# Graph-attention stack on eight cores: contiguous weight and input loads, vectors spread on chip, 1/std applied after the products, leaky ReLU in place in PSUM, and a new order on every engine

## The chip, the cores and the metric

One Trainium2 chip (trn2), all 8 cores. Each core works on its own 8 of the 64 graphs and the cores exchange nothing. The metric is the device time in microseconds of the slowest core, the median of several executions. The kernel before takes 140.1 us (three executions, 139.55 to 141.63).

## The reference

Each graph has 128 nodes with 256 features and a 128x128 adjacency matrix. Four attention layers follow each other; each takes `h = relu(layernorm(x))` and adds its result to `x`.

```
h = max(layernorm(x), 0); x += L0(adj, h)   # GAT, 4 heads of 128, elu, then a second GAT (heads summed, W2)
h = max(layernorm(x), 0); x += L1(h, adj)   # scores = (hW'+b) attn (hW'+b)^T, masked softmax, elu
h = max(layernorm(x), 0); x += L2(h, adj)   # leaky(e_src + e_dst), softmax, only the 16 largest weights, elu
h = max(layernorm(x), 0); x += L3(h, adj)   # leaky(s1 + s2), softmax, elu
layernorm(x) = (x - mean) / sqrt(var + 1e-5)
gat: xl = x @ W;  e = leaky_relu(asrc[:, :, None] + adst[:, None, :], 0.2), masked; softmax; attn @ xl + bias
```

## The kernel before, in words

**Tiling.** One tile is one graph: 128 nodes on the 128 partitions, 256 features along the free dimension. Graph `u` is half `g = u % 2` of pair `p = u // 2`. Everything stays in SBUF; only x, adj and the weights are loaded (L280, L283) and 8 results of 128 KB stored (L305).

**Layers and names.** The letters are the attention stages: the first GAT layer (names ending in `0`, four heads), `B` (the second GAT layer), `C`, `D` and `E` (layers L1, L2, L3). The residual before layer norm number `k` is `res[k]`. For each graph and each `k`: DVE `statistics` (L1377), `mean_and_variance` (L1382), `variance_and_eps` (L1387), `negative_mean` (L1392); POOL `reciprocal_std` (`rstd = (var+eps)^-0.5`, L351) and `normalise` (`norm = (x - mean) * rstd`, L358); PE turns `norm` into PSUM (`turn_norm`, L605); ACT copies it with ReLU (`relu_copy`, L985) as the rounded high part of `hT`, DVE takes the rest as the low part (`low_h`, L1438). Products with weights are three passes of float32r matmuls (high x high, high x low, low x high), issued by `mm`, L507. All weights are split in the same way, W1 in one piece (`weights_high(1)`, `w1_low`).

**Scores.** `scores0` and `scores` put a mask plus one score per row into a PSUM bank. ACT `scaled` (L1020, L993 for the four heads) writes `relu((1-s)/s * (z + bias))` to SBUF, DVE `leaky_and_maximum` (L1413, a fused custom operation with its accumulator read) makes from that and the bank the negated leaky ReLU and its maximum, ACT `exponentials` (L1028, L1001) reads it from SBUF. The scale `(1-s)/s` is folded into the score columns: `scale_cols1` and the factors of `columns` (L1306: 16 dot products of weight rows with a vector).

**What sets the order.** Every engine runs a list written out by hand, one call for each step, with semaphores between engines; each PE step also names the step after which its PSUM bank is free, and the table `BANK` says which of 8 banks it takes. So an engine runs strictly in its list's order. SyncE (SP) issues all loads in one queue, in program order: `b1` and the 8 vectors in `rows` are broadcast from DRAM to all 128 partitions:

```
load(b1_s[:, :, 0:HALF_HID], b1.rearrange("(a t n) -> a t n", a=1, t=2).to_broadcast([P, 2, HALF_HID]), "b1_in")
load(rows_s[:, :, :], rows.rearrange("(a r) n -> a r n", a=1).to_broadcast([P, ROWS, DIM]), "rows_in")
```

PE starts with 13 matmuls on ones (`warm_up`).

## Time and profile before

| what | value |
|---|---|
| median of the executions | 140.1 us (139.55 to 141.63) |
| span of the profiled execution, core 6, the slowest of 8 | 138.4 us |
| spans of the 8 cores in it | 135.3 to 138.4 us |
| PE, DVE, ACT, POOL busy | 119.6, 107.7, 97.5, 85.8 us |
| bytes moved by DMA on this core | 7.00 MB |

The span runs from the first to the last instruction of a core. The profile gives no second time for the profiled execution; its span is 1.7 us below the median of the executions, and lies below the lowest of them, 139.55, by 1.2 us. Busy time of PE is matmul time as modelled, with overlaps counted once; an engine's busy share says how full its own queue is, not whether it sets the end.

### The profile page before, as it was taken

The page shows a single profiled execution, that of the slowest core. Times are in us where ns is not written, and L with a number is a line of the kernel's source. Part 1 is how long each engine was busy: PE and PEld are TensorE (multiplying, and loading weights), DVE is VectorE, ACT ScalarE, POOL GpSimd, SP SyncE. Part 2 cuts the span into 40 slices and gives each one's busy share as a digit, 9 for nine tenths or more (in the row PEclk, how much of TensorE's full clock was granted, in tenths as well). Part 3 has the DMA queues.
Part 4 walks back from the last instruction along what each step waited for, and adds up shares of the span by engine and source line. Part 5 has one row for each costly group of instructions (what it writes and reads, how often), then busy time and mean ns, then how long its engine had stood idle before and what let it go on. Part 6 is the DMA issues. An engine that isn't in the chain of part 4 may idle for free.

```text
span 138.4 us, 3018 instructions; the slowest of 8 cores (135.3 to 138.4 us)
## 1 busy us (share of the span) xinstructions
PE 119.6 (86%) x829; PEld 106.4 (77%) x829; DVE 107.7 (78%) x491; ACT 97.5 (70%) x342; POOL 85.8 (62%) x120
## 2 busy tenths in 40 slices
PE   6949999649999799999999999988988897897940
PEld 5639989529999687999999999988968673595620
DVE  1358479198899998996888759598999999987342
ACT  3032148635899849889916865777898899999990
POOL 3504207083780568898499597659876649995270
PEclk9985699986999999999999999999999999999996
DMA  3999887100000000000000000000000000011113
GB/s 85 209 319 255 245 314 214 32 2 0 2 0 5 2 0 0 0 7 0 0 0 5 0 2 7 0 0 0 0 0 5 2 0 2 0 38 43 38 62 127
DMA packets 6815, 7.00 MB, mean 51 GB/s; under 512 B 784, under 2 KB 6416, under 8 KB 6672
## 3 DMA queue, kind: packets, MB, share of 16 engines
q1 hardware_dynamic: 6384, 6.82, 17.0%
q8 instruction: 7, 0.11, 0.3%
q10 hardware_dynamic: 416, 0.01, 0.2%
q14 instruction: 8, 0.07, 0.1%
HBM read 5.77 MB, written 1.05 MB: 49 GB/s over the span
## 4 chain that ended last, share of the span: by engine, by line
PE 33%; DVE 21%; POOL 13%; SPq 10%; DMA 9%; ACT 6%; issue 5%; ACTq 1%; DVEq 0%; POOLq 0%
PE ps L507 26%; DMA res<-in_x 9%; SPq L283 8%; POOL res L386 6%; DVE scratch L1306 5%; POOL norm L358 4%; POOL rstd L351 3%; DVE work L1413 2%; ACT work L1055 2%; DVE res L1521 2%; DVE work L1294 2%; PE ps L693 1%; DVE split L1438 1%; PE ps L605 1%; PE ps L593 1%
## 5 line engine op out<-in xcount | busy, mean ns | idle before, releaser
L507 PE MATMUL ps<-w_s,split 128*128 128x258 f32 (+1 forms) x288 | 43.6, 301 | 1.0 <-DVE split L1438 0.5
L507 PEld LDWEIGHTS ps<-w_s,split 128*128 128x128 f32 x288 | 38.4, 198 | 2.6 <-issue 2.2
L351 POOL TENSOR_TENSOR rstd<-vare,minus_half 128x1 f32<-128x1 f32 x32 | 19.6, 620 | 18.6 <-DVE vare L1387 18.4
L386 POOL TENSOR_TENSOR res<-res,work 128x256 f32<-128x256 f32 x24 | 17.8, 744 | 9.4 <-ACT work L1055 9.3
L358 POOL TENSOR_SCALAR norm<-res,nmean,rstd 128x256 f32<-128x256 f32 x32 | 19.4, 611 | 0.8
L507 PE MATMUL ps<-val,work 128*128 128x256 f32 x64 | 19.4, 394 | 0.6 <-DVE val L1294 0.4
L1377 DVE BATCH_NORM_STATS2 stats<-res 128x6 f32<-128x256 f32 x32 | 12.9, 416 | 5.9 <-DMA res<-in_x 5.7
L365 POOL TENSOR_TENSOR work<-work,rden 128x512 f32<-128x512 f32 x8 | 8.4, 1052 | 13.3 <-DVE rden L1425 13.3
L1521 DVE SCALAR_TENSOR_TENSOR res<-work,res 128x256 f32<-128x256 f32 x24 | 11.9, 506 | 4.4 <-POOL res L386 3.2
L1413 DVE CUSTOM_DVE_ANT_0 work<-ps,work 128x128 f32<-128x128 f32 x56 | 13.7, 281 | 1.9 <-ACT work L1020 1.3
L1001 ACT ACTIVATE work<-work,nmax 128x128 f32<-128x128 f32 x32 | 12.4, 395 | 1.5 <-DVE nmax L1413 1.4
L377 POOL TENSOR_TENSOR split<-work,split 128x512 fp32r<-128x512 f32 x8 | 10.5, 1318 | 3.8 <-DVE split L1452 3.8
L1055 ACT ACTIVATE work<-ps,rden 128x256 f32<-128x256 f32 x24 | 11.3, 483 | 0.6 <-PE ps L507 0.4
L1438 DVE SCALAR_TENSOR_TENSOR split<-ps,split 128x256 fp32r<-128x256 f32 x24 | 9.8, 412 | 2.3 <-ACT split L985 2.2
L507 PEld LDWEIGHTS ps<-val,work 128*128 128x128 f32 x64 | 9.8, 190 | 2.0 <-issue 1.5
L1062 ACT ACTIVATE work<-ps,rden 128x256 f32<-128x256 f32 x24 | 11.2, 489 | 0.0
L605 PE MATMUL ps<-ident,norm 128*128 128x128 f32 x48 | 9.4, 293 | 2.0 <-POOL norm L358 1.7
L1028 ACT ACTIVATE work<-work,nmax 128x128 f32<-128x128 f32 x24 | 9.6, 402 | 1.6 <-DVE nmax L1413 1.6
L993 ACT ACTIVATE work<-ps,work 128x128 f32<-128x128 f32 x32 | 8.8, 384 | 2.5 <-PE ps L632 2.5
L693 PE MATMUL ps<-ident,work 128*128 128x128 f32 x32 | 8.5, 282 | 2.1 <-DVE work L1512 1.1
L985 ACT ACTIVATE split<-ps 128x256 fp32r<-128x256 f32 x24 | 9.1, 386 | 1.3 <-PE ps L605 1.3
L1306 DVE CUSTOM_DVE_ANT_0 scratch<-w_in,rows_s 128x256 f32<-128x256 f32 x16 | 9.7, 651 | 0.0
(98 smaller groups left out, 286.1 us busy)
## 6 DMA issues: line engine op xcount, KB each, us to landing
res<-in_x SPq DMA_DIRECT2D x4, 256.0 KB, 8.5
w_in<-in_w SPq DMA_DIRECT2D x2, 512.0 KB, 9.0
rows_s<-in_rows SPq DMA_DIRECT2D x1, 1024.0 KB, 12.7
out<-res SPq DMA_DIRECT2D x8, 128.0 KB, 1.8
w1t_in<-in_w1t SPq DMA_DIRECT2D x1, 512.0 KB, 7.2
adj_s<-in_adj SPq DMA_DIRECT2D x1, 512.0 KB, 8.6
w_in<-in_w SPq DMA_DIRECT2D x2, 256.0 KB, 12.6
b_s<-in_b SPq DMA_DIRECT2D x1, 256.0 KB, 11.4
```

The lines of the kernel that those rows point to most:

```text
L351: nc.gpsimd.tensor_tensor(rstd[:, p, g:g + 1], vare[:, p, g:g + 1], minus_half[:, :], ALU.pow)\
L358: nc.gpsimd.tensor_scalar(norm[:, p, g, :], res[k][:, p, g, :], nmean[:, p, g:g + 1], rstd[:, p, g:g + 1], ALU.add, ALU.mult).then_inc(sem ...
L386: nc.gpsimd.tensor_tensor(res[k + 1][:, p, g, :], res[k][:, p, g, :], pos(p, g), ALU.add)\
L507: return nc.tensor.matmul(out_, lhsT, rhs, start=start, stop=stop)
L1001: ins = nc.scalar.activation(attn0(g, p)[:, h, :], attn0(g, p)[:, h, :], ACT.Exp, scale=-1.0, bias=nmax0[:, p, g, h:h + 1], accum_out=den0 ...
L1055: nc.scalar.activation(pos(p, g), bank(f"o{X}", u)[:, 0:DIM], ACT.Relu, scale=rden[:, p, g:g + 1])\
L1062: nc.scalar.activation(elu(p, g), bank(f"o{X}", u)[:, 0:DIM], ACT.Exp, scale=rden[:, p, g:g + 1])\
L1306: return nc.vector.tensor_tensor_reduce(scratch, w, v, factor, 0.0, ALU.mult, ALU.add, into)\
L1377: nc.vector.bn_stats(stats[:, p, g, :], res[k][:, p, g, :]).then_inc(sem(f"stat{k}"), 1)
L1413: return nc.vector.tensor_tensor_reduce(out_, z, out_, -slope, LARGEST, ALU.add, ALU.min, largest)
L1438: nc.vector.scalar_tensor_tensor(out=hT[:, p, LOW, :, mine], in0=chunks(bank(f"tr{k}", u)[:, 0:DIM]), scalar=0.0, in1=hT[:, p, HIGH, :, mi ...
L1521: nc.vector.scalar_tensor_tensor(out=new, in0=elu(p, g), scalar=1.0, in1=new, op0=ALU.min, op1=ALU.add)\
```

## The change

1. The host hands over every array in the layout of its tile (`by_chunk`, `by_pair`, `by_half`), so that each partition reads one run of 2 KB or more, where most loads had several of 512 B or 1 KB; W2, W3 and W4 come with two empty columns. No arithmetic is moved to the host.
2. W1 and W1^T are loaded, rounded and used in halves, adj in halves; the order of the loads is new.
3. The vectors are no longer broadcast by DMA. One load on ACT's queue brings them as columns (128x28); `spread` (five times four PE transposes) turns them into rows in PSUM, and ACT `copy_rows` copies them out.
4. `normalise` is on DVE: `max(x - mean, 0)` without 1/std for layer norms 0, 2 and 3 (the ReLU commutes with a positive factor), and with 1/std for layer norm 1. 1/std is applied behind the products: in `bias_values0` and in `copy_values`. `negative_mean` is gone, the ReLU of `relu_copy` too.
5. ACT writes the leaky ReLU (Prelu) of the scores in place in the PSUM bank, DVE takes the negated maximum from there with one reduction, ACT's exponential reads the bank. The bank is thus held until the exponential is done. `scale_cols1` is gone.
6. The lists of all engines and the bank table are new.

```
-    "warm": (7,), "cf0": (1,), "cf1": (3,), "t1": (2,), "c": (6,), "m": (7,), "w2s": (5,), "tr1": (7, 6, 0, 5),
+    "warm": (0,),
+    "tr0": (1, 1, 3, 3, 0, 5, 6, 5),
...
+            def load_w1(half):
+                load(w1_in[:, half, :, :], w1[:, half, :, :], f"w1_in{half}")
...
-            load(b1_s[:, :, 0:HALF_HID], b1.rearrange("(a t n) -> a t n", a=1, t=2).to_broadcast([P, 2, HALF_HID]), "b1_in")
...
-            load(rows_s[:, :, :], rows.rearrange("(a r) n -> a r n", a=1).to_broadcast([P, ROWS, DIM]), "rows_in")
...
-            def normalise(k, u):
-                p, g = where(u)
-                pool.wait_ge(*done(f"pow{k}", u))
-                pool.wait_ge(*done(f"nm{k}", u))
-                nc.gpsimd.tensor_scalar(norm[:, p, g, :], res[k][:, p, g, :], nmean[:, p, g:g + 1],
-                                        rstd[:, p, g:g + 1], ALU.add, ALU.mult).then_inc(sem(f"norm{k}"), 1)
...
+            def spread(i, after=None):
+
+                bank_free(after)
+                if i == 0:
+                    pe.wait_ge(*done("ident", 0))
+                    pe.wait_ge(sem("columns_in"), 16)
+                for c in range(VECTOR_CHUNKS):
+                    ins = nc.tensor.matmul(cols(bank("row", i), c), vector_columns(i, c).to_broadcast([P, P]), ident[:, :],
+                                           start=True, stop=True, is_transpose=True)
+                ins.then_inc(sem("row"), 1)
...
-                once(pe, u, "w1l", f"coefl{half}")
+                once(pe, u, f"w1l{half}", f"coefl{half}")
...
+            act.dma_start(columns_s[:, :], columns_in).then_inc(sem("columns_in"), 16)
...
+            def copy_rows(i):
+
+                act.wait_ge(*done("row", i))
+                if i == B1:
+                    nc.scalar.activation(b1_s[:, :, 0:HALF_HID], chunks(bank("row", i)), ACT.Copy, bias=1.0).then_inc(sem("rows"), 1)
+                else:
+                    nc.scalar.activation(flat2(rows_s[:, i, :, :]), bank("row", i), ACT.Copy).then_inc(sem("rows"), 1)
...
-                nc.scalar.activation(prob(p, g), bank(f"z{X}", u)[:, 0:NODES], ACT.Relu,
-                                     scale=rise(SLOPE[X]), bias=val[:, p, g, ROW[X]:ROW[X] + 1]).then_inc(sem(f"az{X}"), 1)
+                z = bank(f"z{X}", u)[:, 0:NODES]
+                nc.scalar.activation(z, z, ACT.Prelu, bias=val[:, p, g, ROW[X]:ROW[X] + 1], alpha=SLOPE[X])\
+                    .then_inc(sem(f"az{X}"), 1)
...
-                src, sign = (bank("sC", u)[:, 0:NODES], 1.0) if X == "C" else (prob(p, g), -1.0)
+                z = bank("sC" if X == "C" else f"z{X}", u)[:, 0:NODES]
...
-                nc.scalar.activation(val[:, p, g, :], bank(f"w{X}", u)[:, 0:DIM + 2], ACT.Copy).then_inc(sem(f"wc{X}"), 1)
+                act.wait_ge(*done(f"pow{LAYER[X]}", u))
+                nc.scalar.activation(val[:, p, g, :], bank(f"w{X}", u)[:, 0:DIM + 2], ACT.Identity,
+                                     scale=rstd[:, p, g:g + 1]).then_inc(sem(f"wc{X}"), 1)
...
+            def normalise(k, u):
+
+                p, g = where(u)
+                dve.wait_ge(*done(f"aggr{k}", u))
+                if k == 1:
+                    dve.wait_ge(*done("pow1", u))
+                    nc.vector.tensor_scalar(norm[:, p, g, :], res[k][:, p, g, :], mv[:, p, g, 0:1], rstd[:, p, g:g + 1],
+                                            ALU.subtract, ALU.mult).then_inc(sem("norm1"), 1)
+                else:
+                    nc.vector.tensor_scalar(norm[:, p, g, :], res[k][:, p, g, :], mv[:, p, g, 0:1], 0.0,
+                                            ALU.subtract, ALU.max).then_inc(sem(f"norm{k}"), 1)
...
-                tt(val0(g, p)[:, half, :], bank(name, u)[:, 0:HALF], b1_s[:, half, :], ALU.add).then_inc(sem(("xbl", "xbr")[half]), 1)
+                dve.wait_ge(*done("pow0", u))
+                nc.vector.scalar_tensor_tensor(out=val0(g, p)[:, half, :], in0=bank(name, u)[:, 0:HALF], scalar=rstd[:, p, g:g + 1],
+                                               in1=b1_s[:, half, :], op0=ALU.mult, op1=ALU.add).then_inc(sem(("xbl", "xbr")[half]), 1)
...
-                leaky_and_maximum(prob(p, g), bank(f"z{X}", u)[:, 0:NODES], SLOPE[X], nmax[:, p, g:g + 1])\
-                    .then_inc(sem(f"mx{X}"), 1)
+                nc.vector.tensor_reduce(nmax[:, p, g:g + 1], bank(f"z{X}", u)[:, 0:NODES], AX.X, ALU.max, negate=True)\
+                    .then_inc(sem(f"mx{X}"), 1)
```

How the lists move, at three places. First the queue of SP behind its first load (the first x), before: `res0` is x (a pair of graphs), `w1_in` W1, `w1t_in` its transpose, `adj_s` adj, `b_s` the first bias, `rows_s` the eight vectors.

```order
L283 DMA w1_in<-in_w1 128x2x512
L283 DMA w1t_in<-in_w1t 128x4x256
L280 DMA res0<-in_x 128x2x256
L283 DMA adj_s<-in_adj 128x8x128
L283 DMA b1_s<-in_b1 128x2x256
L283 DMA wl_in<-in_wl 128x2x256
L283 DMA alt_in<-in_alt 128x2x256
L283 DMA wlt_in<-in_wlt 128x2x256
L280 DMA res0<-in_x 128x2x256
L283 DMA w2_in<-in_w2 128x4x256
L283 DMA rows_s<-in_rows 128x2048
L280 DMA res0<-in_x 128x2x256
```

And the same queue with the change, from the first to the fourth x.

```order
L282 DMA res0<-in_x 128x512
L282 DMA w1_in<-in_w1 128x512
L282 DMA w1t_in<-in_w1t 128x512
L282 DMA w1_in<-in_w1 128x512
L282 DMA w1t_in<-in_w1t 128x512
L282 DMA res0<-in_x 128x512
L282 DMA adj_s<-in_adj 128x512
L282 DMA res0<-in_x 128x512
L282 DMA wl_in<-in_wl 128x512
L282 DMA alt_in<-in_alt 128x512
L282 DMA res0<-in_x 128x512
```

The two broadcasts are gone, and the fourth load of x stands in the eleventh place, behind three earlier x and seven other pieces of 256 KB, where it had everything but W3 and W4 ahead of it.

Second, PE from the end of its warm-up to its first products with W1 (`w1_s` with 260 columns), before:

```order
L605 MATMUL ps<-ident,norm 128x128 [waits norm0,constants]
L605 MATMUL ps<-ident,norm 128x128
L507 MATMUL ps<-cols1_s,w1t_in 128x2 [waits w1t_in,cols1]
L507 MATMUL ps<-cols1_s,w1t_in 128x2 x3
L605 MATMUL ps<-ident,norm 128x128 [waits norm0]
L605 MATMUL ps<-ident,norm 128x128
L507 MATMUL ps<-cols1_s,w1t_in 128x2 x4
L507 MATMUL ps<-w1_s,split 128x260 [waits lo0,scores_low,w1l]
L507 MATMUL ps<-w1_s,split 128x260 x5
```

With the change (`columns_s` transposed is a `spread`, `columns_s,w1t_in` the score columns):

```order
L509 MATMUL ps<-ident,columns_s 128x128 [waits columns_in,constants]
L509 MATMUL ps<-ident,columns_s 128x128 x3
L478 MATMUL ps<-columns_s,w1t_in 128x2 [waits w1t_in0,columns_in]
L478 MATMUL ps<-columns_s,w1t_in 128x2 x3
L585 MATMUL ps<-ident,norm 128x128 [waits norm0,lo0]
L585 MATMUL ps<-ident,norm 128x128
L478 MATMUL ps<-columns_s,w1t_in 128x2 [waits w1t_in1,columns_in,rows]
L478 MATMUL ps<-columns_s,w1t_in 128x2 x3
L478 MATMUL ps<-w1_s,split 128x260 [waits scores_low,lo0,w1_rest]
L478 MATMUL ps<-w1_s,split 128x260 x5
```

The first products with W1 stand again behind both halves of the score columns; one spread is put ahead of them and one between the first two graphs.

Third, POOL (GpSimd) in the last third of the program, before, with `rstd` the power, `norm` the normalisation and `res` a residual sum:

```order
L386 TENSOR_TENSOR res0<-res1,work 128x256
L351 TENSOR_TENSOR rstd<-vare,minus_half 128x1
L386 TENSOR_TENSOR res0<-res1,work 128x256
L358 TENSOR_SCALAR norm<-res1,nmean,rstd 128x256
L351 TENSOR_TENSOR rstd<-vare,minus_half 128x1
L386 TENSOR_TENSOR res1<-res0,work 128x256
L358 TENSOR_SCALAR norm<-res0,nmean,rstd 128x256
L351 TENSOR_TENSOR rstd<-vare,minus_half 128x1 x2
L358 TENSOR_SCALAR norm<-res0,nmean,rstd 128x256
L358 TENSOR_SCALAR norm<-res1,nmean,rstd 128x256
L386 TENSOR_TENSOR res1<-res0,work 128x256 x2
```

And the matching stretch with the change:

```order
L389 TENSOR_TENSOR res1<-res0,work 128x256
L389 TENSOR_TENSOR res0<-res1,work 128x256
L363 TENSOR_TENSOR rstd<-vare,minus_half 128x1
L389 TENSOR_TENSOR res0<-res1,work 128x256
L389 TENSOR_TENSOR res1<-res0,work 128x256
L363 TENSOR_TENSOR rstd<-vare,minus_half 128x1 x2
L389 TENSOR_TENSOR res1<-res0,work 128x256
L363 TENSOR_TENSOR rstd<-vare,minus_half 128x1
L389 TENSOR_TENSOR res1<-res0,work 128x256 x2
L363 TENSOR_TENSOR rstd<-vare,minus_half 128x1
L389 TENSOR_TENSOR res0<-res1,work 128x256 x2
```

The `norm` steps are off POOL; what is left alternates between powers and residual sums. On DVE each graph's norm now stands behind its statistics and, in most places, ahead of its `variance_and_eps`, which is what POOL's power waits for.

## Rows read from the trace of the kernel before

**Rows 1.** The page: engines, DMA rate in 40 slices of 3.46 us, chain by line.

```profile
PE 119.6 (86%) x829; PEld 106.4 (77%) x829; DVE 107.7 (78%) x491; ACT 97.5 (70%) x342; POOL 85.8 (62%) x120
...
GB/s 85 209 319 255 245 314 214 32 2 0 2 0 5 2 0 0 0 7 0 0 0 5 0 2 7 0 0 0 0 0 5 2 0 2 0 38 43 38 62 127
...
PE ps L507 26%; DMA res<-in_x 9%; SPq L283 8%; POOL res L386 6%; DVE scratch L1306 5%; POOL norm L358 4%; POOL rstd L351 3%; DVE work L1413 2%; ACT work L1055 2%; DVE res L1521 2%; DVE work L1294 2%; PE ps L693 1%; DVE split L1438 1%; PE ps L605 1%; PE ps L593 1%
```

**Rows 2.** Windows: start:end us, length, busy us (instructions) of each engine, clock, DMA share, GB/s.

```profile
0.00:12.50 12.50, 9.30 (x33) 7.62 (x33) 5.27 (x28) 3.17 (x5) 3.69 (x14) 0.88 0.85 220
12.50:29.40 16.90, 13.85 (x88) 12.99 (x88) 10.86 (x51) 7.83 (x30) 5.86 (x10) 0.89 0.60 181
29.40:52.50 23.10, 21.20 (x163) 19.79 (x163) 22.13 (x98) 18.15 (x65) 13.33 (x13) 0.93 0.01 1
52.50:90.00 37.50, 37.43 (x301) 35.64 (x302) 30.10 (x130) 28.04 (x100) 30.25 (x37) 1.00 0.01 2
90.00:106.00 16.00, 14.55 (x106) 12.86 (x105) 15.36 (x74) 13.50 (x47) 13.02 (x20) 1.00 0.00 1
106.00:122.50 16.50, 13.94 (x85) 10.54 (x86) 15.87 (x83) 14.89 (x55) 12.09 (x21) 1.00 0.00 1
122.50:138.40 15.90, 9.32 (x59) 6.92 (x57) 8.10 (x34) 11.91 (x45) 7.54 (x11) 0.92 0.20 67
```

**Rows 3.** Timeline of PE's start: start us, length us, what, idle before it.

```profile
9.16 1.53 PE L507 MATMUL ps<-cols_s,w1t_in 128*128 128x2 f32 x8 [1.99 <-DMA w1t_in<-in_w1t]
...
12.58 4.81 PE L507 MATMUL ps<-w_s,split 128*128 128x260 f32 x24
```

**Rows 4.** The chain in order of time, the fourth x: start us, us.

```profile
14.54 12.69 DMA res<-in_x
```

**Rows 5.** Waits of DVE and PE: us in total, times, longest us.

```profile
DVE stats L1377 <- DMA res<-in_x: 5.7, 2, 3.2
...
PE ps L641 <- POOL work L365: 3.1, 1, 3.1
```

**Rows 6.** Groups by form: count, busy us, mean ns, idle before them.

```profile
L1413 DVE CUSTOM_DVE_ANT_0 work<-ps,work 128x128 f32<-128x128 f32 x56 | 13.7, 281 | 1.9 <-ACT work L1020 1.3 <-ACT work L993 0.4
...
L1055 ACT ACTIVATE work<-ps,rden 128x256 f32<-128x256 f32 x24 | 11.3, 483 | 0.6 <-PE ps L507 0.4
...
L1028 ACT ACTIVATE work<-work,nmax 128x128 f32<-128x128 f32 x24 | 9.6, 402 | 1.6 <-DVE nmax L1413 1.6
...
L1040 ACT ACTIVATE val<-ps 128x258 f32<-128x258 f32 x16 | 6.3, 395 | 1.1 <-PE ps L507 1.1
...
L1431 DVE SCALAR_TENSOR_TENSOR work<-work,ps 128x512 f32<-128x512 f32 x8 | 5.4, 680 | 1.1 <-ACT work L1015 1.0
...
L1413 DVE DVE_READ_ACCUMULATOR2_ANT nmax<- 128x1 f32 x56 | 4.5, 81 | 0.0
...
L1392 DVE TENSOR_SCALAR nmean<-mv 128x1 f32<-128x1 f32 x32 | 4.3, 144 | 0.2
...
L1028 ACT ACTIVATE work<-ps,nmax 128x128 f32<-128x128 f32 x8 | 2.9, 367 | 2.4 <-DVE nmax L1476 2.3
...
L1400 DVE TENSOR_SCALAR masks<-adj_s 128x256 bf16<-128x256 int32 x4 | 1.1, 287 | 0.0
```

**Rows 7.** Timeline: the last graph's norm before layer E.

```profile
123.96 0.43 DVE L1377 BATCH_NORM_STATS2 stats<-res 128x6 f32<-128x256 f32 x1
...
124.93 0.66 POOL L351 TENSOR_TENSOR rstd<-vare,minus_half 128x1 f32<-128x1 f32 x1 [0.41 <-DVE vare L1387]
...
125.69 0.55 POOL L358 TENSOR_SCALAR norm<-res,nmean,rstd 128x256 f32<-128x256 f32 x1
...
126.39 0.41 PE L605 MATMUL ps<-ident,norm 128*128 128x128 f32 x2 [0.70 <-POOL norm L358]
```

**Rows 8.** Timeline near 89 us: a DVE step beside a POOL step.

```profile
89.19 1.27 POOL L371 TENSOR_TENSOR split<-hT_whole,split 128x512 fp32r<-128x512 f32 x1
...
89.26 1.48 DVE L1521 SCALAR_TENSOR_TENSOR res<-work,res 128x256 f32<-128x256 f32 x1 [0.75 <-POOL res L386]
```

More of the change, by code:

```diff
@@ L992, in scaled0 @@
                 for h in range(HEADS):
[L993 to L994 removed]
+                    ins = nc.scalar.activation(cols(bank("z", u), h), cols(bank("z", u), h), ACT.Prelu,
+                                               bias=score(val0(g, p), 1, h), alpha=SLOPE_L0)
                 ins.then_inc(sem("az"), 1)
```

1475 lines of the change are left out of this document (731 added, 744 removed), and 31 rows, old and new, of the table BANK.

## Prediction

> **What bounds the kernel now.** I first looked at the spans of the cores: they lie within 3 us and no die stands apart, so the slowest core's page speaks for all. The page [rows 1] shows no engine full over the whole span: PE is busy 86%, the highest. Its row of DMA rates shows the transfers only in the first eight slices of 3.46 us, and its chain of waits by line carries 9% on the load of x, 8% on SyncE's issues, and 4% and 3% on POOL's normalisation and power, beside 26% on PE. So there are stages with different limits, and the windows [rows 2] are the view to work from. The reader is to see four things there. (a) To 12.5 us little runs. (b) From 12.5 to 29.4 nothing is full: DVE 10.86 of 16.9 us. From 29.4 to 52.5 DVE is full, 22.13 of 23.1 us. (c) From 52.5 to 90 PE is full, 37.43 of 37.5 us. (d) From 90 to 122.5 DVE is full again, 15.36 + 15.87 = 31.2 of 32.5 us, with POOL at 25.1 beside it; after that all engines have gaps. The timeline [rows 3] dates the start of real work: score columns at 9.16, behind a wait for W1^T; first products at 12.58. The chain in order of time [rows 4] shows why (b) is slack: the fourth x is issued at 14.54 and takes 12.69 us, to 27.23. The waits [rows 5] give the price: DVE waits 5.7 us for x, once for 3.2 us (the other is the first x), and the longest wait of PE, 3.1 us, is for an attention weight step of POOL that stood behind it.
>
> **The change part by part.** I sum against the profiled execution, span 138.4 us, and carry the difference to the median of 140.1 us, that is, I take the 1.7 us between them as unchanged.
>
> *Loads.* Gone are 1.31 MB of broadcasts (1024 + 256 KB) of about 5.8 MB read and landed. By the rates [rows 1] the queue had moved 0.29, 1.02, 2.12 and 3.01 MB at the ends of the first four slices. With the change the fourth x is the eleventh piece of 262 KB, 2.88 MB in all, so at the old rates it passes at 13.3 us; the old landing was up to 3 us later than such a count, so 13.3 to 17 us in place of 27.2. That is 10 us of margin, so whether 2 KB runs raise the rate doesn't matter for the sum: if the rate stays at today's, the broadcasts and the order alone do it. Both halves of W1 and W1^T with the first x are the same 1.31 MB at the head of the queue as before. PE's list has both halves of the score columns ahead of the first products, so only half of them starts early: the second starts near today's 9.16 and takes 1.53 us [rows 3], and the first products start at about 11.0, 1.6 us earlier. A rule of the Trainium skill speaks against the halves (DMA: Bandwidth & Descriptors, section Bandwidth): transfers should be batched to 1 MiB or more, with a fixed cost of about 2 us for each; by it the two further pieces would cost up to 4 us if they were served one by one. In this case's row of rates [rows 1] the first four slices moved 3.01 MB in pieces of 256 and 512 KB, more than one piece in each slice of 3.46 us, so pieces overlap, and the sum leaves this out.
>
> *Front (to 52.5 us).* DVE needed 10.86 + 22.13 = 33.0 us of work in the 40 us from 12.5 [rows 2]. Changes on DVE here: eight norms come. The trace has no such operation on DVE; the nearest row is the mask conversion of the same 256 columns from SBUF to SBUF, 287 ns [rows 6]; POOL's own took 0.55 [rows 7], which is the upper end. I take 0.30: +2.4 us. Eight negative means of 0.144 go: -1.2. The maxima of four heads were four fused steps, 13.7 / 56 = 0.24 us each, 0.98 a graph, with a read each; now one pass over 512 columns, for which the nearest row is 0.68 (the 512-column step from PSUM): -0.30 x 8 = -2.4. Together -1.2; the other end is with norms at 0.55, +0.8. I take nothing. The bias step gets a scale from SBUF and keeps its two streams: nothing. So 33.0 us remain, from 11.0 on. At the share of the window that has no loads in it, 22.13 / 23.1 = 0.96, that takes 34.4 us, to 45.4: 7.1 us gained. At the old pace less only the 3.2 us wait (36.8 us) it is 47.8: 4.7 gained. I take 7.1, since the 0.96 is the row of just this work without loads. PE must follow: 251 matmuls of these windows, at the 37.43 / 301 = 0.124 us that a matmul takes where PE is full, are 31.2 us, and 20 spread transposes, two in 0.41 us [rows 7], are at most 4.1 more: 35.3, to 46.3. That is near DVE's time, and if the spreads' cover is gone they cost 1 us. ACT gets five copies of 512 columns, at most twice the 0.483 of a 256-column one, 4.8 us, and loses one; it is busy only 3.17 + 7.83 us in the first 29.4, so they hide.
>
> *Middle.* PE is full with the same products: nothing.
>
> *Scores.* The leaky ReLU in PSUM has no row; the two forms of the exponential bound it: 402 ns from SBUF, 367 from PSUM [rows 6]. The exponential itself moves to the second form, -0.035. An accumulator read of 0.081 goes off each single-head maximum. The value copy gets a scale from SBUF: the nearest pair is 395 without and 483 with one, +0.09. These edits are worth -0.1 to +0.1 us a graph and layer on a path; I take nothing, and only count the reads in DVE's load below.
>
> *Late (from 90 us).* Rows 7 are the last graph's norm: statistics begin at 123.96, the power starts at 124.93 and takes 0.66, the norm starts at 125.69 and takes 0.55, PE starts at 126.39; 2.43 us. With the change the norm needs only mean: 0.97 + 0.30 + 0.15 of hop = 1.4, so 1.0 us less in layer norms 2 and 3; layer norm 1 keeps its power. The power then stands beside the products (the value copy waits for it), and its cover is the turn, two copies and six products. More than latency goes: POOL's queue carried power and norm, 3% and 4% of the chain [rows 1], 4.2 + 5.5 = 9.7 us, nearly all here. What takes their place is DVE, already full to 122.5. About 18 of its norms fall there: 18 x (0.30 - 0.144) = +2.8; some 14 accumulator reads go: -1.1; together +1.7. So the late part gives between -9.7 + 1.7 = -8.0 (all of POOL's share goes) and +1.7 (DVE hides none of it). I take half of POOL's share, since DVE shares the path there: -4.8 + 1.7 = -3.1.
>
> **Sum:** -7.1 - 3.1 = -10.2: span 128.2, median 140.1 - 10.2 = 129.9 us.
>
> **The rivals.**
> *POOL's whole share goes (faster still).* For it: DVE's last norm no longer waits and POOL's residual sums come on time; against it: 31.2 of 32.5 us on DVE. 140.1 - 7.1 - 8.0 = 125.0.
> *Front only.* DVE takes the norms exactly where it is full, and the late part gives +1.7: 140.1 - 7.1 + 1.7 = 134.7.
> *Banks.* The PSUM bank of the scores is now held through the exponential, about 0.40 us longer, and PE's waits name exponentials where they named maxima. If no other of the eight banks is free in each of the 24 single-head cases, PE, full in the middle, loses 24 x 0.40 = 9.6: 129.9 + 9.6 = 139.5, no change. Against it: PE's longest wait now is not for a bank [rows 5], and a bank held longer hurts only where all eight are taken.
> *Slower: DVE's norms queue behind POOL.* At 89.26 a residual sum of DVE took 1.48 us, with a POOL step of 1.27 begun at 89.19 [rows 8], and it ended with it; so some DVE steps stand still while POOL works. If each of the 24 norms of layers 1 to 3 waits out a power of 0.66, that is +15.8, with the +1.7 and no late gain: 140.1 - 7.1 + 17.5 = 150.5. From about 8 of the 24 on (5.3 + 1.7) the front's gain is eaten. The Trainium skill (SBUF — State Buffer, section Who interferes with whom) has this as a rule: DVE steps with two SBUF inputs, or single-input ones in a two-port mode, and POOL steps exclude each other for a whole instruction; the new norm is of the second kind. By that rule, rows 8 agree. Against the price: POOL loses 32 norms, and a stall needs POOL at work just then.
> *That it doesn't do what it says:* the long runs may leave the rate as it is. The sum doesn't use a higher one.
>
> **How the numbers follow.** Forecast 0.46; all of POOL's share 0.20 (125.0); front only 0.20 (134.7); banks 0.09 (139.5); slower 0.05 (150.5). The first three are faster by over 2% (below 137.3), about what a measurement of this kernel can tell: 0.86; within 2%: 0.09; slower: 0.05. The bounds of the terms give 140.1 - 7.1 - 8.0 = 125.0 and 140.1 - 4.7 + 1.7 = 137.1; I widen the low end by the 1 us that faster long runs may bring at the start: 124.0 to 137.1.
>
> **What would show it right or wrong.** Right: DVE's first statistics of the fourth pair before 18 us; first products with W1 near 11; no DVE wait for x over 1 us; DVE near 0.96 from there; PE full from about 45 us; norm rows near 0.30 us on DVE, and the span from statistics to the turn near 1.4. Wrong: first products still at 12.5 (the ordering of ACT or DVE takes it); a mean norm above 0.6 us, or POOL steps under most long DVE steps (the port); PE waits for exponentials in the middle (banks); the late stretch as long as now, 48 us, with DVE full (front only). The forecast fails most easily in the front's 0.96, which new orders may not reach, and in the half taken of POOL's share.

## The result, and the profile after

The changed kernel takes **142.3 us** (142.01 to 142.76, four executions) against 140.7 for the kernel before on the same chip: ratio 1.012, 95% interval 1.007 to 1.018. The forecast was 129.9 us, range 124.0 to 137.1. The profiled execution took 142.76 us, its slowest core 141.0; the other seven lie between 138.5 and 139.7. Now and then an execution of any of these kernels falls into a slower state at a lower clock, and the ratios here and below leave such executions out, while medians and ranges in us have all of them.

The page of that core, to be read beside [rows 1]:

```profile
span 141.0 us, 2960 instructions; the slowest of 8 cores (138.5 to 141.0 us)
...
PE 125.4 (89%) x848; PEld 109.9 (78%) x848; DVE 113.5 (81%) x411; ACT 99.9 (71%) x347; POOL 66.1 (47%) x88
...
PEclk9975799999996589999999999999999999999996
...
GB/s 69 231 275 228 337 138 0 2 0 0 5 0 0 0 0 5 0 0 2 0 7 0 0 2 0 5 0 2 0 5 0 0 2 0 5 40 37 74 0 149
```

The loads end about two slices earlier, POOL is 20 us less busy, and yet PE and DVE are each 6 us busier. The windows show where the time went. The same cuts as [rows 2], of the changed kernel (columns: start and end, length, busy us and matmuls of PE, weight loads, busy us of DVE, ACT, POOL, granted clock, DMA):

```profile
12.50:29.40 16.90, 16.36 (x117) 15.40 (x117) 15.30 (x60) 11.11 (x44) 5.88 (x8) 0.90 0.39 129
29.40:52.50 23.10, 19.62 (x128) 17.28 (x127) 19.96 (x47) 15.44 (x53) 12.69 (x10) 0.85 0.00 1
52.50:90.00 37.50, 37.19 (x288) 34.28 (x286) 30.44 (x104) 24.85 (x91) 19.20 (x22) 1.00 0.01 2
```

and four coarser stretches, in the same columns, of the kernel before:

```profile
0.00:30.00 30.00, 23.73 (x125) 21.21 (x126) 16.72 (x81) 11.00 (x35) 10.10 (x23) 0.89 0.69 193
30.00:60.00 30.00, 28.12 (x220) 26.18 (x219) 28.49 (x120) 25.29 (x89) 19.44 (x17) 0.94 0.01 2
60.00:90.00 30.00, 29.93 (x242) 28.65 (x241) 23.15 (x104) 20.91 (x76) 23.59 (x32) 1.00 0.01 2
90.00:138.40 48.40, 37.81 (x248) 30.32 (x247) 39.33 (x189) 40.31 (x143) 32.65 (x50) 0.97 0.07 23
```

and of the changed kernel:

```profile
0.00:30.00 30.00, 26.62 (x160) 24.29 (x160) 20.75 (x85) 15.87 (x54) 8.33 (x19) 0.89 0.53 150
30.00:60.00 30.00, 26.48 (x182) 23.66 (x181) 24.56 (x59) 22.34 (x81) 16.61 (x13) 0.89 0.00 1
60.00:90.00 30.00, 29.74 (x227) 27.30 (x227) 25.24 (x91) 17.35 (x60) 15.28 (x18) 1.00 0.01 2
90.00:141.00 51.00, 42.56 (x286) 34.64 (x284) 42.98 (x181) 44.37 (x155) 25.84 (x38) 0.98 0.06 22
```

Count matmuls (the changed kernel has 19 more in all, 20 of them spreads). At 30 us it is 35 ahead. Between 30 and 60 it does 182 where the old one did 220, and the lead is gone. Behind 90 us it has 286 matmuls in 51.0 us and the old one 248 in 48.4, which is not the same work. To compare like with like, cut both kernels where 500 and where 286 matmuls are left to do (a matmul that lies across a cut is counted on both sides). Before:

```profile
0.00:58.50 58.50, 50.35 (x329) 45.90 (x330) 43.84 (x195) 34.79 (x119) 28.04 (x39) 0.91 0.36 100
58.50:85.20 26.70, 26.63 (x217) 25.40 (x215) 21.43 (x97) 18.62 (x68) 21.52 (x28) 1.00 0.01 2
85.20:138.40 53.20, 42.61 (x289) 35.06 (x287) 42.41 (x201) 44.09 (x159) 36.22 (x55) 0.98 0.06 21
```

and with the change:

```profile
0.00:61.20 61.20, 54.30 (x349) 49.15 (x350) 46.32 (x144) 39.09 (x137) 25.71 (x33) 0.89 0.26 74
61.20:89.60 28.40, 28.14 (x216) 25.72 (x215) 23.83 (x87) 16.28 (x55) 14.24 (x18) 1.00 0.01 2
89.60:141.00 51.40, 42.96 (x288) 35.01 (x286) 43.38 (x182) 44.56 (x155) 26.10 (x39) 0.98 0.06 22
```

On the slowest cores the front is 2.7 us longer, the middle 1.7 us longer and the late part 1.8 us shorter; on the other seven the first cut lies at 57.9 to 60.0 us where it lay at 55.3 to 58.6. So the late part did get faster; the front's lead was won by 30 us and lost before 60. The timelines of the changed kernel show how (columns: start, duration, engine, line, operation, tiles, count, and in brackets a wait ahead of it). First PE:

```profile
38.82 1.23 PE L478 MATMUL ps<-w_s,split 128*128 128x258 f32 x9
41.23 0.44 PE L585 MATMUL ps<-ident,norm 128*128 128x128 f32 x2 [1.17 <-DVE work L1423]
42.17 0.44 PE L585 MATMUL ps<-ident,norm 128*128 128x128 f32 x2 [0.51 <-ACT work L986]
42.45 2.84 PE L478 MATMUL ps<-t_s,wl_in 128*128 128x256 f32 x8
45.86 2.94 PE L478 MATMUL ps<-w_s,split 128*128 128x260 f32 x12 [0.57 <-DVE split L1289]
```

DVE of the changed kernel, just ahead of that stretch and in it:

```profile
32.63 1.87 DVE L1298 CUSTOM_DVE_ANT_0 scratch<-w_in,rows_s 128x256 f32<-128x256 f32 x1
34.43 0.41 DVE L1298 CUSTOM_DVE_ANT_0 scratch<-w_in,rows_s 128x256 f32<-128x256 f32 x1
...
37.04 1.49 DVE L1298 CUSTOM_DVE_ANT_0 scratch<-w_in,rows_s 128x256 f32<-128x256 f32 x1
38.45 1.52 DVE L1298 CUSTOM_DVE_ANT_0 scratch<-w_in,rows_s 128x256 f32<-128x256 f32 x1
...
40.50 0.67 DVE L1423 SCALAR_TENSOR_TENSOR work<-work,ps 128x512 f32<-128x512 f32 x1
41.10 1.18 DVE L1298 CUSTOM_DVE_ANT_0 scratch<-w_in,rows_s 128x256 f32<-128x256 f32 x1
```

and POOL beside it:

```profile
31.82 2.39 POOL L355 TENSOR_TENSOR w_s<-w_in,w_s 128x1032 fp32r<-128x1032 f32 x1
36.86 2.83 POOL L382 TENSOR_TENSOR split<-work,split 128x512 fp32r<-128x512 f32 x2 [2.64 <-DVE split L1442]
40.72 1.28 POOL L355 TENSOR_TENSOR w_s<-w_in,w_s 128x516 fp32r<-128x516 f32 x1 [1.03 <-ACT w_s L928]
```

L1298 is a dot product of `columns`. A dot takes 0.41 us, but each one that starts beside a long POOL step ends about 0.3 us behind that step: five of the eight from 32 to 45 us take 7.5 us together instead of 2.1. Behind them stands `elu0(2)` (L1423), whose bank the turn of graph 6 needs, and PE waits 1.17 us for it. On this core the granted clock then falls to half until 50 us, so twelve products take 2.94 us; on cores 1 and 3 to 7 it doesn't (1.00 from 24 to 60 us), and they have gaps too (5.0 us in these 36 us) and only 197 or 198 matmuls from 30 to 60. So the gaps are common to all cores. That the clock makes the 1.3 to 2.5 us by which the slowest core is behind the others is likely, but no run shows it.

### The profile page after: what moved, and what is told of

It is laid out like the page before. It is cut to its first block, busy times and chain, and to the rows that moved or that the text cites. A ratio compares the mean times of both kernels' runs of the same rounds, so it can differ in the third digit from the quotient of the medians.

```text
span 141.0 us, 2960 instructions; the slowest of 8 cores (138.5 to 141.0 us)
## 1 busy us (share of the span) xinstructions
PE 125.4 (89%) x848; PEld 109.9 (78%) x848; DVE 113.5 (81%) x411; ACT 99.9 (71%) x347; POOL 66.1 (47%) x88
## 4 chain that ended last, share of the span: by engine, by line
PE 40%; DVE 39%; issue 7%; ACT 6%; DMA 4%; POOL 2%; DVEq 1%; ACTq 0%
PE ps L478 31%; DVE res L1511 5%; DVE stats L1363 4%; DVE norm L1384 4%; DMA res<-in_x 4%; DVE scratch L1298 4%; DVE split L1289 3%; PE ps L621 2%; DVE nmax L1460 2%; PE ps L585 2%; DVE work L1405 2%; DVE mv L1368 1%; DVE work L1490 1%; DVE nmax L1411 1%; ACT work L1042 1%
## 5 line engine op out<-in xcount | busy, mean ns | idle before, releaser
L478 PE MATMUL ps<-w_s,split 128*128 128x258 f32 (+1 forms) x288 | 46.7, 308 | 1.8 <-DVE split L1289 1.1
L478 PEld LDWEIGHTS ps<-w_s,split 128*128 128x128 f32 x288 | 40.1, 203 | 4.4 <-DVE split L1289 3.0
L363 POOL TENSOR_TENSOR rstd<-vare,minus_half 128x1 f32<-128x1 f32 x32 | 18.5, 590 | 28.4 <-DVE vare L1373 28.4
L1014 ACT ACTIVATE work<-ps,nmax 128x128 f32<-128x128 f32 x32 | 12.0, 382 | 4.4 <-DVE nmax L1460 2.9
L1511 DVE SCALAR_TENSOR_TENSOR res<-work,res 128x256 f32<-128x256 f32 x24 | 11.4, 486 | 2.7 <-ACT work L1049 1.6
L1042 ACT ACTIVATE work<-ps,rden 128x256 f32<-128x256 f32 x24 | 11.4, 488 | 1.1 <-PE ps L478 1.0
L585 PEld LDWEIGHTS ps<-ident,norm 128*128 128x128 f32 x48 | 5.6, 150 | 8.4 <-issue 3.8
L986 ACT ACTIVATE work<-ps,nmax 128x128 f32<-128x128 f32 x32 | 11.4, 403 | 0.7 <-DVE nmax L1411 0.7
L478 PEld LDWEIGHTS ps<-val,work 128*128 128x128 f32 x64 | 10.1, 189 | 1.8 <-ACT work L1020 1.0
L1298 DVE CUSTOM_DVE_ANT_0 scratch<-w_in,rows_s 128x256 f32<-128x256 f32 x16 | 11.4, 752 | 0.0
L1289 DVE TENSOR_TENSOR split<-ps,split 128x256 fp32r<-128x256 f32 x24 | 9.5, 412 | 1.9 <-ACT split L970 1.8
L1020 ACT ACTIVATE work<-ps 128x128 f32<-128x128 f32 x32 | 8.8, 305 | 2.0 <-PE ps L673 1.9
L978 ACT ACTIVATE ps<-ps,work 128x128 f32<-128x128 f32 x32 | 9.0, 372 | 1.4 <-PE ps L612 1.4
L928 ACT ACTIVATE w_s<-w_in 128x512 fp32r<-128x512 f32 (+2 forms) x5 | 3.6, 721 | 8.6 <-DMA w_in<-in_w 5.2
```

The costliest lines, as they stand in the source:

```text
L363: nc.gpsimd.tensor_tensor(rstd[:, p, g:g + 1], vare[:, p, g:g + 1], minus_half[:, :], ALU.pow)\
L478: return nc.tensor.matmul(out_, lhsT, rhs, start=start, stop=stop)
L585: ins = nc.tensor.transpose(cols(bank(f"tr{k}", u), c, P), norm[:, p, g, c * P:(c + 1) * P], ident[:, :])
L986: ins = nc.scalar.activation(attn0(g, p)[:, h, :], cols(bank("z", u), h), ACT.Exp, bias=nmax0[:, p, g, h:h + 1], accum_out=den0[:, p, g, h ...
L1014: nc.scalar.activation(prob(p, g), z, ACT.Exp, bias=nmax[:, p, g:g + 1], accum_out=den[:, p, g:g + 1])\
L1042: nc.scalar.activation(pos(p, g), bank(f"o{X}", u)[:, 0:DIM], ACT.Relu, scale=rden[:, p, g:g + 1])\
```

## Experiments

Ratios are to the kernel before on the same chip; the changed kernel's own is 1.012.

**1. Dots late.** In the changed kernel the steps of W3 and W4 move behind 55 us:

```
-            columns(3, 0)   columns(3, 1)   columns(4, 0)   columns(4, 1)     # DVE, from 32 us
+            ... maximum("B", 3)  columns(3, 0) ... residual_b(2)  columns(4, 1)
-            weights_low(3) ... weights_low(4)                                 # POOL, from 40 us
+            low_hid(6)  weights_low(3) ... low_hid(7)  weights_low(4)
```

> The changed kernel, with the eight dot products for W3 and W4 (DVE columns(3, .) and columns(4, .)), ACT's rounding of W3 and W4 and POOL's low parts of them moved behind about 55 us in their lists. Theory A (the lead of the front is lost between 33 and 50 us, because DVE's dot products stand still under POOL's steps, eight dots take 8.7 us there, and PE's turns and products wait behind them): PE has 65 to 75 matmuls in 40 to 50 us where it had 32 to 51, its gaps at 40 and 45 us go, and the time falls by 4 to 6 us, to 136 to 138. Rival (the work only moves; PE is full in the middle and DVE in the end, so nothing is won): 141 to 143.

142.2 us, ratio 1.010 (1.000 to 1.020): nothing. But PE's gaps from 24 to 60 us fell from 5.0 to 0.9 us, and it had 235 to 238 matmuls from 30 to 60. From 60 to 90 it then had only 188, with 4.5 us of gaps: ACT's rounding of W3 waited 1.55 us for the dots with `copy_weights0(6)` behind it, and `weights_low(3)` stood on POOL ahead of `low_h1(0)`, for which PE waited 1.2 us. Theory A was right about the stretch and wrong about the time.

**2. Fourth x early**, in the kernel before:

```
             load_x(2)
+            load_x(3)
             load(w2_in[:, :, 0:DIM], ...)
             load(rows_s[:, :, :], ... .to_broadcast([P, ROWS, DIM]), "rows_in")
-            load_x(3)
```

> The kernel before, with one edit: the load of the fourth x stands right behind the third, ahead of W2 and of the 1 MB broadcast of the vectors. Theory A (the late x did cost the front its time): DVE's wait of 3.2 us goes and the time falls by 4.7 to 7.1 us, to 133 to 136. Rival (the front had slack elsewhere: W2, the vectors or PE's order from 30 us on set the pace): 139 to 140.5, with the 3.2 us found again as idle time of PE or DVE between 28 and 60 us.

139.75 us, ratio 0.995 (0.991 to 0.998). DVE no longer waits for that x on any core, and it is worth 0.8 us, not 4.7 to 7.1: inside the rival's range.

**3. Normalisation on DVE**, in the kernel before, the rest of its lists untouched:

```
-            negative_mean(k, u)         # DVE, for k = 0, 2, 3
+            normalise(k, u)             # max(x - mean, 0)
-            normalise(k, u)             # POOL
```

> The kernel before, with only the normalisation changed: layer norms 0, 2 and 3 as max(x - mean, 0) on DVE in the place of the negative mean, 1/std applied in the bias step and in the value copy; layer norm 1 stays on POOL. Theory A (the step of the prediction): 1.0 us less from statistics to turn in each of two layers, POOL 13 us less busy, DVE 2.5 us more, time down 2 to 4 us, to 136 to 138.5. Rival (DVE is full in the front and in the end, so its added steps eat it): 140 to 142. Rival (DVE's steps stand under POOL's powers): mean norm above 0.6 us, 143 or more.

143.2 us, ratio 1.024 (1.015 to 1.033): slower. The norm takes 0.38 us in the mean (0.34 alone), the bias step with its scale 0.476 where it took 0.42. The window behind 90 us:

```profile
90.00:140.80 50.80, 39.19 (x254) 31.21 (x252) 42.60 (x189) 41.70 (x146) 25.49 (x36) 0.98 0.07 22
```

DVE has 3.3 us more there than the old kernel, and the stretch is 2.4 us longer, for 254 matmuls after 248. The total is as high as the second rival said, but its mark, a mean norm above 0.6 us, is not there. In this order the shorter chain from statistics to turn buys nothing.

**4. Leaky ReLU in PSUM**, in the kernel before, with every `after=("mx...", u)` of PE made `after=("ex...", u)` and one exponential of ACT a step earlier:

```
-                    ins = nc.scalar.activation(attn0(g, p)[:, h, :], cols(bank("z", u), h), ACT.Relu, scale=..., bias=...)
+                    ins = nc.scalar.activation(cols(bank("z", u), h), cols(bank("z", u), h), ACT.Prelu, bias=..., alpha=SLOPE_L0)
```

> The kernel before, with only the scores changed: leaky ReLU by ACT in place in PSUM, a plain maximum of DVE from there, the exponential from the bank, which is so held until the exponential is done (every PE step that waited for a maximum waits for the exponential; one exponential of ACT stands one step earlier in its list). Theory A: worth nothing in PE's time, DVE 4 us less busy, 139 to 141. Rival (banks): PE full in the middle waits 0.4 us more in each of up to 24 cases, 144 to 150, with PE's waits naming exponentials.

143.9 us, ratio 1.029 (1.021 to 1.037). PE waits for exponentials 1.9 to 2.8 us between 30 and 50 us, and 2.1 us once more later.

**5. Dots placed.** The changed kernel again, with the same steps where run 1 had gaps:

```
+            bias_values_b(3)  columns(3, 0)  columns(3, 1)
+            bias_values_c(0)  columns(4, 0) ... bias_values_c(1)  columns(4, 1)
```

> The changed kernel, with the eight dots again out of the stretch from 33 to 45 us, now where DVE and POOL have gaps in the run with late dots: W3's four behind bias_values_b(3) (about 56 us), its rounding behind scaled(B, 3), its low part behind low_hid(4); W4's four behind bias_values_c(0) and (1), its low part behind low_h1(3). In that run PE was 25 matmuls ahead at 60 us and 12 behind at 90, with 4.8 us of gaps between. Theory B (the front is worth its time, and only the places of these steps gave it back, first at 40, then at 63 to 77 us): gaps of PE under 1.5 us from 24 to 60 and under 2.5 us from 60 to 90, statistics(1, 5) at 77 to 79 us instead of 82, time 137 to 139. Rival (something else paces the stretch from 60 to 90, and the gaps come back under another name): statistics(1, 5) at 81 to 82 us, 141 to 142.5.

140.5 us, ratio 0.998 (0.994 to 1.003), gaps 0.6 to 1.1 us from 24 to 60 and 1.8 to 2.5 us from 60 to 90, `statistics(1, 5)` at 77.8. Theory B holds in each sign, with 1.5 us less gain than hoped for.

**6. Banks held**, the kernel before with its arithmetic untouched: only PE's waits change, and one exponential of ACT stands a step earlier, as in run 4.

```
-            attend0(2, after=("mx", 5))
+            attend0(2, after=("ex", 5))          # and 30 more
```

> The kernel before with its arithmetic untouched: only every PE step that took a score bank over after its maximum now waits for the exponential (one exponential of ACT stands one step earlier). Theory B (the 3.5 us of the leaky ReLU in PSUM are the banks): PE waits for exponentials at the same three places of the first layer, 2 to 3 us in all, time up by 2 to 4 us, to 142.5 to 144.5. Rival (the cost was ACT's or DVE's new operations, or the late fourth x of that run): 140 to 141.

145.4 us, ratio 1.035 (1.025 to 1.044), above the forecast of Theory B: the held banks alone cost as much as the whole scores edit of run 4 (1.029). Whether its new operations give 0.6% back can't be told, as the two intervals overlap. PE's waits (us in total, times, longest), with rows that are not in [rows 5] at all:

```profile
PE ps L507 <- ACT work L1001: 2.8, 3, 1.3
PE ps L507 <- ACT work L1028: 2.2, 1, 2.2
```

**7. All the arithmetic in the old order:** edits of runs 2, 3 and 4 together.

> The kernel before with its own lists and banks, the fourth x loaded early, and both edits of the arithmetic together: normalisation on DVE with 1/std behind the products, and the leaky ReLU in PSUM with held banks. Theory B (the parts cost by themselves and add: -0.8, +3.3, +3.5 us of the single runs): 145 to 147, so that the new lists, banks and W1 in halves are worth some 4 us. Rival (the two edits help each other, since the maxima and reads that go free DVE for the norms): 141 to 143.

144.8 us, ratio 1.030 (1.022 to 1.037), between the two forecasts: the parts would add to 4.8%. The new lists, banks and load layout are therefore worth 1.8%, 2.5 us; run 16 will show that the layout alone can give 1.1%. For its last 286 matmuls this run needs 56.9 us, where the kernel before needs 53.2 and the changed one 51.4. So the arithmetic makes the late part slower in the old order, and only with the new lists is it faster.

**8. Norms doubled** in the changed kernel. The edit reached only layers 2 and 3, so it added 16 passes, not 24:

```
+                    nc.vector.tensor_scalar(elu(p, g), res[k][:, p, g, :], mv[:, p, g, 0:1], 0.0, ALU.subtract, ALU.max)
```

> The changed kernel with every normalisation of layer norms 1, 2 and 3 preceded by a second pass of the same form into a spare tile on DVE: 24 steps of 0.34 to 0.41 us, 8 to 10 us of DVE. Theory B (DVE is on the path from 90 us on, and partly before): the time rises by 5 to 8 us, most of it behind 90 us, so the 16 norms of layers 2 and 3 themselves cost about what they take. Rival (DVE's share there waits on others): under 3 us.

148.0 us, ratio 1.052 (1.043 to 1.062): 5.6 us more than the changed kernel for one row of DVE, and the stretch behind 90 us goes from 51.0 to 57.0. The added passes as a group (shapes, count, busy time, mean ns):

```profile
L1385 DVE TENSOR_SCALAR work<-res,mv 128x256 f32<-128x256 f32 x16 | 6.5, 406 | 0.0
```

A microsecond of DVE there costs about 0.9 us.

**9. Old scores in the new order:** ACT's scaled ReLU to SBUF, DVE's fused step, the exponential from SBUF; PE's list and waits as changed, so the banks are still held until the exponential.

```
-                nc.vector.tensor_reduce(nmax0[:, p, g, :], bank("z", u)..., AX.X, ALU.max, negate=True)
+                for h in range(HEADS):
+                    ins = leaky_and_maximum(attn0(g, p)[:, h, :], cols(bank("z", u), h), SLOPE_L0, nmax0[:, p, g, h:h + 1])
```

> The changed kernel with the scores computed as before: ACT's scaled ReLU to SBUF, DVE's fused leaky ReLU and minimum with its accumulator read, the exponential from SBUF, the score columns scaled; PE's list, the banks and its waits for the exponential stay as changed. Theory B (in the old order the held banks cost 3.5%, in the new one the bank table hides them, and what the edit gives is DVE's time): DVE 5 to 6 us more busy, half of it in the end, time up by 1 to 4 us, to 143.5 to 146.5. Rival (the new operations are no gain: the Prelu in PSUM and the maximum from there are as slow): within 1 us of 142.3.

145.7 us, ratio 1.041 (1.036 to 1.047), 2.9% above the changed kernel: with the banks held on both sides, the new operations gain 4 us in the new order. The like pair in the old order is run 4 against run 6, 0.6%, inside the noise. What holding the banks costs in the new order was not run.

**10. 1/std first** in layer norms 2 and 3, with the value copy unscaled, the ReLU back in the copy and the low part, and some steps of POOL and DVE moved so that the lists still work:

```
-                if k == 1:
-                    dve.wait_ge(*done("pow1", u))
+                if k != 0:
+                    dve.wait_ge(*done(f"pow{k}", u))
```

> The changed kernel with 1/std ahead of the products again in layer norms 2 and 3, still on DVE: the normalisation waits for POOL's power, the value copy is unscaled, the ReLU is back in the copy and the low part; three powers stand earlier in POOL's list, since they would deadlock. Theory B (taking the power off the way is worth its latency at each of the 16 norms, of which DVE can't fill all): time up by 3 to 8 us, to 145 to 150, behind 80 us, with DVE waits for rstd of 6 to 12 us. Rival (DVE's queue is the limit there and the power hid beside it): 142 to 143.5.

161.3 us, ratio 1.155 (1.148 to 1.161), far outside every forecast. Two rows of its waits (us in total, times, longest):

```profile
DVE norm L1379 <- POOL rstd L363: 16.1, 18, 1.9
PE ps L585 <- DVE norm L1379: 14.2, 14, 2.5
```

A norm on DVE that waits for POOL stops all of DVE, where on POOL it stopped only POOL. In this order the norms of layers 2 and 3 can stand on DVE only because 1/std comes later; another order for this arithmetic was not tried.

**11. W4's dots in one place**, where POOL is idle:

```
-            bias_values_c(0)  columns(4, 0) ... bias_values_c(1)  columns(4, 1)
+            maximum("B", 7)  columns(4, 0)  columns(4, 1)
```

> As the run with the dots placed in gaps (140.5 us), but W4's four dots in one place ahead, behind maximum(B, 7), where POOL is idle; in that run they stood at 74.3 to 77.4, one of them for 1.32 us beside POOL's low_h1, and ACT and PE waited for what stood behind (2.1 and 1.2 us). Theory B: those waits go, four dots at 0.35 us each, 0.8 to 1.5 us off: 139 to 140. Rival (PE's and ACT's order there takes it): 140.3 to 141.

**138.4 us**, ratio 0.987 (0.980 to 0.993): below both kernels, and 2.5% below the changed one, by the places of eight dots and of the steps that belong to them. All 16 dots together now take 5.8 us, 0.41 each, where they took 11.4 in the changed kernel. The gain is more than Theory B's 0.8 to 1.5 us over run 5.

**12. First x alone:** `sp.wait_ge(sem("x_in0"), 16)` behind `load_x(0)`.

> As the run named placed2, and SP holds all loads behind the first x until that has landed. Theory B (the first x shares the DMA engines with four loads issued within 2 us and so lands at 4.4 to 7.4 us by core instead of 3.8; alone it would be there by 3.8 on all cores, but W1 follows 2.5 us later): first statistics at 3.5 to 4.2 on every core, W1's first half at 7 to 8 us, first products 10 to 11.5 on every core, time within 1 us of placed2, the spread of the cores smaller. Rival (the loads' order is what the slowest core waits for): 1.5 us or more faster.

140.0 us, ratio 1.001 (0.998 to 1.004), 1.5% slower than run 11 on the same chip. The first x lands by 3.5 to 4.2 us on every core, as expected, but the second one slips from between 9.3 and 12.1 us to between 11.4 and 15.0, and takes all back and more.

**13. PE kept warm.** Run 11 with `warm_up(0, 18)` and two short ones of 4 and 2 matmuls further on. The reason is in the windows of two cores of run 11. Core 0 (span 131.4 us):

```profile
8.00:9.00 1.00, 0.86 (x9) 0.77 (x7) 0.81 (x3) 0.60 (x4) 0.00 (x0) 1.00 0.80 219
0.00:30.00 30.00, 27.61 (x190) 24.77 (x191) 24.24 (x93) 18.92 (x59) 11.50 (x21) 1.00 0.49 150
```

Core 3 (136.6 us), whose PE had been idle for 1.95 us before its first turn at 7.71 us, where core 0 had no such gap. Its clock is 0.51 from 8 to 9 us and 0.83 to 30 us; it reads as fully busy there with 8 matmuls, one fewer than core 0, since each takes longer:

```profile
8.00:9.00 1.00, 1.00 (x8) 1.00 (x6) 0.90 (x2) 0.47 (x3) 0.96 (x2) 0.51 1.14 350
0.00:30.00 30.00, 26.39 (x148) 24.19 (x149) 19.59 (x77) 14.52 (x48) 8.31 (x19) 0.83 0.52 150
```

> The run named placed2 with 12 more matmuls on ones into a spare bank: 18 instead of 12 ahead of the first turn, 4 behind the first product group, 2 behind the third turn, at about 0.43 us each. There the slowest core's PE was idle for 1.95 us before the first turn, its granted clock was 0.50 from 8 to 18 us, it had 148 matmuls by 30 us and a span of 136.6; core 0 had no such gap, clock 1.00, 190 matmuls by 30 us and 131.4. Theory C (the clock in the front, and not the loads as such, makes that difference): clock 1.00 on all cores, some 165 to 185 matmuls of the kernel's own by 30 us, time 3 to 5 us down, 133.5 to 135.5. Rival (core 0 was early because its loads came 2.5 us earlier; a full clock only waits for them): 137.5 to 139.

137.7 us, ratio 0.986 (0.981 to 0.990): no difference from run 11. The clock was 1.00 to 30 us on seven cores and they had 182 to 187 matmuls by then, up to 12 of them fillers; these cores span 133.3 to 134.9 us, where all but core 0 of run 11 span 135.1 to 136.6. The eighth, at 0.94 to 30 us, is the slowest with 135.9, 0.7 us less than the slowest of run 11. So the 3 to 5 us of Theory C don't come. By these two executions, on different chips, a full clock may be worth 1 to 2 us on seven cores, and it didn't reach the one that sets the time. Core 0 of run 11 also had its second x by 9.3 us, the others by 10.1 to 12.1; that this made it early is likely, not shown.

**14. Spreads twice** on run 11.

> The run named placed2 with each of the five spreads' four transposes issued twice, 20 more on PE (3.3 us of busy time by the rows of the changed kernel, 2.1 us at the rate of a turn). The prediction gave the spreads 1 us if their cover is gone. Theory B (PE is full from 12.5 to 52.5 us, so a spread costs what it takes): 2 to 3.5 us more, 140.4 to 142. Rival (they fill gaps): under 1 us more.

Two executions took 138.2 and 138.4 us, two 140.6 and 141.1. The lower pair is where run 11 is (138.4), which speaks for "fills gaps", but two executions don't decide it against "costs what it takes".

**15. Kernel before, kept warm:** 6 matmuls on ones behind its first turn.

> The kernel before with 6 more matmuls on ones between the first turn and the score columns, where its PE was idle for about 2 us on the slowest core and the granted clock fell to 0.50 until 16 us. Theory C: clock 1.00 from 9 us on, products at 0.10 us instead of 0.20, time 1 to 3 us down where the fourth x comes early, nothing where DVE waits for it; 138 to 140. Rival (all of it is taken by the wait for the fourth x): 140 to 141.

140.8 us, ratio 1.002 (0.996 to 1.007): nothing, as its rival said. The clock to 30 us rose only from 0.83 to 0.89 on the eight cores to 0.89 to 0.94, so a full clock was not tested.

**16. Long runs alone:** the kernel before with the host's layout and nothing else.

```
-            load(w1t_in[:, :, :], w1t.rearrange("(h f) k -> f h k", f=HF), "w1t_in")
+            load(w1t_in[:, :, :], w1t, "w1t_in")                    # and so for x, adj and the other weights
```

> The kernel before with only the host's layout of the changed kernel for x, adj and the weights, so that a partition reads one run of 2 to 4 KB; same order, same broadcasts. Theory C (the rate of 300 GB/s is set elsewhere; the rows before and after show the same rate in the middle slices; what the SP queue's issues and the four loads beside the first x cost may even come out worse): fourth x at 25 to 28 us, first x at 4 to 7 us, time within 1 us of 140.1. Rival (long runs are what brought x by 15 us): fourth x before 22 us, 137 to 138.5.

138.55 us, ratio 0.989 (0.986 to 0.993): a gain of 1.5 us that I had denied. Its loads end a slice earlier, the fourth x lands at 22.7 to 24.5 us instead of 24.3 to 27.2, and the first x lands later (4.0 to 6.9 us on the eight cores instead of 3.6 to 4.1).

**17. Dots of one column** on run 13 (the score columns of W2, W3 and W4 are not computed).

> The run named kept_warm (137.7 us) with all 16 dot products on one column instead of 256; the score columns of W2, W3 and W4 are then wrong, everything else is done. DVE has some 4 to 5 us less work, all of it from 26 to 78 us. Theory D (what is left of the front's lead goes where DVE and POOL stand in each other's way, so DVE's steps still pace the stretch to 90 us): 2.5 to 5 us down. Rival (from 30 us on PE and the chains through it set the pace, and the dots now lie in gaps): under 1 us.

137.8 us, ratio 0.980 (0.972 to 0.989), against 0.986 (0.981 to 0.990) with them: the rival was right, and in these places the dots cost under 1 us, if anything. What takes the rest of the lead isn't they.

## Why the prediction was wrong, step by step

**Loads: right in their sign.** First products at 11.8 us on the slowest core and 9.2 to 12.0 on the others (forecast 11.0), no DVE wait for any later x on the slowest core, 0.6 to 2.6 us for the second one or for adj on five others. I left the further pieces' fixed cost out of the sum; the first x then landed at 4.4 to 7.4 us instead of 3.6 to 4.1. Run 16 shows that the long runs alone can do this, with the next three loads issued at nearly the same times as before (1.2, 1.7 and 2.2 us after 1.3, 1.8 and 2.3); why is open. The Trainium skill (DMA: Bandwidth & Descriptors, section Bandwidth) asks for transfers of 1 MiB or more; here the pieces, all but one of 256 or 258 KB, reached 337 GB/s over a slice of the page.

**Front: the step that failed.** It read "33.0 us remain, from 11.0 on. At the share of 0.96 ... that takes 34.4 us, to 45.4", and PE "to 46.3". Measured, DVE was busy for 19.96 of the 23.1 us, 0.86, its work from 12.5 to 52.5 us was 35.3 us instead of 33.0, and PE reached the point with 500 matmuls left 2.7 us later than before instead of some 7 us earlier. The 0.96 was no rate at which DVE does work. It held dots that stood still beside POOL (one of 1.50 us at 47.94 in the kernel before, too), and the same work in the new list met more of them: 16 dots of 0.752 us in the mean after 0.651, +1.6 us. The greater part is that DVE's list ordered them ahead of what PE needed. 128 matmuls between 29.4 and 52.5 us where 163 had been is the result; runs 1, 5 and 11 show it, though they move the dots together with ACT's and POOL's steps for W3 and W4 and don't part the three. My own rival "DVE's norms queue behind POOL" named the mechanism, with the right mark (a step that ends with POOL's), but for the wrong instruction: norms took 0.407 in the mean instead of 0.30, +2.6 us over 24; five dots took 5.4 us more than alone in the 13 us from 32 to 45, where five in the front of the kernel before had taken 3.8 more. The rule in the Trainium skill (SBUF — State Buffer, section Who interferes with whom) covers both; steps of DVE whose one input is in PSUM kept their time beside POOL, as it says: a maximum of 512 columns (L1411) took 0.67 us at 45.97, beside a POOL step of 1.28 us from 45.88, and 0.68 at 39.90 with POOL idle.

**Middle: "nothing" was wrong.** I took a full PE for one that can't lose. Between the two cuts it is busy for 26.6 of 26.7 us before and 28.1 of 28.4 after, for the same number of matmuls of nearly the same kinds: 1.7 us lost. The profile's own warning, that a busy PE is not PE at its peak, may be why, with short waits under the modelled ends of matmuls; no run tests it.

**Scores: priced at nothing, and worth something in both orders.** Banks held through the exponential got 0.09 and +9.6 us; alone, in the old order, they cost 3.5% (run 6). The new bank table seems to hide them: PE's waits name exponentials for 0.5 us. The new operations gain 2.9% in the new order (run 9) and nothing clear of noise in the old one; DVE's lost pass and reads are the likely reason.

**Late: right in sign, 1.8 us instead of 3.1, and by another mechanism.** The last 286 matmuls took 53.2 us before and 51.4 after. But of the arithmetic alone nothing came (runs 3 and 7), which fits the 0.9 us that an added microsecond of DVE costs there (run 8). The last graph's chain shrank from 2.43 us [rows 7] to 1.79, not 1.4: statistics at 127.65, turn at 129.44. Its norm stood in DVE's queue behind a residual sum and then took 0.77 us, beside a POOL step of 0.73.

**Not settled.** Run 13's 137.7 us is still 8 us above the forecast. The same cuts on the slowest core of run 11:

```profile
0.00:55.20 55.20, 51.50 (x349) 48.03 (x350) 39.21 (x128) 37.64 (x135) 22.82 (x31) 0.91 0.29 82
55.20:84.90 29.70, 28.59 (x217) 25.75 (x216) 27.02 (x103) 17.35 (x57) 15.60 (x19) 1.00 0.01 2
84.90:136.60 51.70, 43.27 (x287) 34.91 (x286) 43.72 (x182) 44.47 (x155) 27.21 (x40) 0.98 0.06 21
```

With the dots placed, the front gains 3.3 us over the kernel before (forecast 7.1), the middle gives 3.0 of them back (forecast nothing), and the late part gains 1.5 (forecast 3.1). The dots (run 17) and the clock in the front (run 13) explain under 1 us each, and giving the first x the queue for itself (run 12) only costs. Why the middle is slower is open; whether chains between PE, ACT and DVE are the reason was not tried.
